# Another order of score, product and value units within a group of four heads

**Trace summary.** The page is one execution under the profiler, slowest core; times in us unless marked ns, Lnnn a source line. Parts: engine busy times, 40 slices in busy tenths (PEclk is TensorE's granted clock), DMA queues, the critical chain, the costliest instruction groups (busy, mean ns, idle before and its releaser), DMA issues.

```text
span 1937.0 us, 30817 instructions
## 1 busy us (share of the span) xinstructions
PE 1737.0 (90%) x10574; PEld 716.4 (37%) x10574; DVE 1371.4 (71%) x2373; ACT 1133.1 (58%) x2396; POOL 307.7 (16%) x407
## 2 busy tenths in 40 slices
PE   4599999998888898899868999999999999999886
PEld 2234444443333345565421222222222222222365
DVE  6577777777666625446598888888888888884386
ACT  3246666665444554233341777777777777777776
POOL 4100000002222124536440000000000000000265
PEclk9679999999888999999865999999999999999998
DMA  7645454432220011222242011111111111000000
GB/s 213 154 89 122 113 145 115 73 38 40 40 40 13 17 30 41 55 63 68 69 113 25 12 19 18 19 19 18 17 18 17 17 18 17 1 2 1 1 20 25
DMA packets 97576, 93.73 MB, mean 48 GB/s; under 512 B 47214, under 2 KB 75507, under 8 KB 95376
## 3 DMA queue, kind: packets, MB, share of 16 engines
q1 hardware_dynamic: 79872, 48.01, 15.5%
q0 software_dynamic: 9920, 37.87, 5.5%
q10 hardware_dynamic: 7632, 5.88, 1.1%
HBM read 48.03 MB, written 40.86 MB: 46 GB/s over the span
## 4 chain that ended last, share of the span: by engine, by line
PE 70%; DVE 13%; ACT 5%; issue 4%; POOL 3%; DMA 2%; ACTq 1%; another core or an unknown queue 1%; POOLq 0%; DVEq 0%; SPq 0%
PE ps L848 20%; PE ps L832 17%; PE ps L799 16%; DVE rowmax L1481 7%; PE ps L1028 3%; PE ps L1008 2%; PE ps L1000 2%; ACT probs L1221 2%; PE ps L864 2%; DMA k_parts<-Q 2%; PE ps L1018 2%; ACTq L1138 1%; PE ps L802 1%; PE ps L835 1%; PE ps L985 1%
## 5 line engine op out<-in xcount | busy, mean ns | idle before, releaser
L1481 DVE TENSOR_REDUCE rowmax<-ps 128x1 f32<-128x1024 f32 (+7 forms) x1024 | 974.9, 987 | 252.0 <-PE ps L802 123.2
L1221 ACT ACTIVATE probs<-ps 128x512 f32<-128x512 f32 (+3 forms) x1792 | 860.3, 556 | 386.0 <-PE ps L832 221.0
L799 PE MATMUL ps<-K,Q 72*128 72x512 bf16 (+3 forms) x1792 | 541.0, 376 | 55.9 <-DVE rowmax L1481 48.3
L832 PE MATMUL ps<-Q,K 75*128 75x512 bf16 (+3 forms) x1792 | 535.6, 361 | 14.7 <-ACT probs L1221 10.6
L848 PE MATMUL ps<-probs,V 128*9 128x512 f32 (+3 forms) x3584 | 445.2, 558 | 0.0
L832 PEld LDWEIGHTS ps<-Q,K 75*128 75x128 bf16 x1792 | 165.4, 98 | 371.9 <-ACT probs L1221 266.4
L799 PEld LDWEIGHTS ps<-K,Q 72*128 72x128 bf16 x1792 | 151.0, 99 | 357.5 <-DVE rowmax L1481 189.6
L580 POOL TENSOR_SCALAR rtmp<-mv 128x4 f32<-128x4 f32 x8 | 1.9, 232 | 806.1 <-DVE mv L1400 806.1
L1726 DVE TENSOR_TENSOR Q<-ps,Q 128x352 f32<-128x352 f32 x78 | 40.9, 524 | 114.2 <-ACT Q L1268 82.7
L802 PE MATMUL ps<-causal,identb 128*128 128x128 bf16 x512 | 116.6, 230 | 0.0
L848 PEld LDWEIGHTS ps<-probs,V 128*9 128x9 f32 x3584 | 60.7, 89 | 144.8 <-ACT probs L1221 76.8
(11 more groups left out here) (227 smaller groups left out, 1423.1 us busy)
## 6 DMA issues: line engine op xcount, KB each, us to landing
dispatch<-wg POOLq DMA_DIRECT2D x16, 1170.0 KB, 9.3
Q<-q_parts SPq DMA_DIRECT2D x288, 64.0 KB
K<-k_parts SPq DMA_DIRECT2D x144, 64.0 KB
q_parts<-Q POOLq DMA_DIRECT2D x16, 384.0 KB, 3.7
Q<-dispatch SPq DMA_DIRECT2D x78, 65.0 KB
probs<-returned SPq DMA_DIRECT2D x8, 512.0 KB, 4.0
k_parts<-Q POOLq DMA_DIRECT2D x8, 384.0 KB, 7.1
V<-v SPq DMA_DIRECT2D x16, 144.0 KB
```

What stands on the lines that cost most here:

```text
L799: last = pe.matmul(buf[:, c:e], Q[0:CROSS, slot, j, i * P:(i + 1) * P], K[0:CROSS, slot, kj, c:e], start=True, stop=not diag)
L832: last = pe.matmul(ps[:, bank, c:HALF], K[0:KROWS, q, kj, t * P:(t + 1) * P], Q[0:KROWS, q, j, h * HALF + c:(h + 1) * HALF], start=True, s ...
L1221: act.activation(probs[:, (4 * m + j) % PR, c:HALF], ps[:, B_BANKS[(4 * m + j) % 3], c:HALF], ACT.Exp, scale=SCALE).then_inc(sl["exp_done" ...
L1481: dve.tensor_reduce(rowmax[:, par, 8 * j + i:8 * j + i + 1], score_a(i % 2)[:, 0:hd.keys(i)], AX, ALU.max).then_inc(sl["max_done"], 1)
```

**Old kernel.**

| | us |
|---|---|
| time, median of 3 (range) | 1924.51 (1921.91 to 1930.03) |
| the profiled execution's own time | 1938.88 |
| span of the profiled execution | 1937.0 |
| TensorE busy | 1737.0 (90%) |
| VectorE busy | 1371.4 (71%) |
| ScalarE busy | 1133.1 (58%) |
| GpSimd busy | 307.7 (16%) |

**Reference program.**

```python
def _L0_attn_ref(h, Wqvk, Wo):          # D = 128, H = 16, HD = 8
    qvk = (h @ Wqvk).reshape(b, s, 3, H, HD)
    q, v, k = (qvk[:, :, 0], qvk[:, :, 1], qvk[:, :, 2])
    scores = jnp.einsum('bshi,bthi->bsth', q, k)
    scores = scores + mask[None, :, :, None]        # causal, s = 1024
    scores = scores / math.sqrt(d)
    weights = jax.nn.softmax(scores, axis=2)
    wv = jnp.einsum('bsth,bthi->bshi', weights, v).reshape(b, s, d)
    return wv @ Wo
...
x = x + _L0_attn_ref(_layernorm(x, axis=-1), L0_attn_Wqvk, L0_attn_Wo)
x = x + _L0_ffn_ref(_layernorm(x, axis=-1), ...)    # 8 experts, top 2
x = x + _L1_attn_ref(_layernorm(x, axis=-1), ...)
x = x + _L1_ffn_ref(_layernorm(x, axis=-1), ...)
```

**Modification.** One string is replaced, that of the first attention. It holds the same letters as often as before: 48 `b`, 32 `a`, 12 `p`, and `c`, `t`, `n`, `m`, `s`.

```diff
 ORDERS = [
-    "bbbbaabpaabbbabapabbbabbpbbbabapcabbbatbpnbababbabbapapaabbababbababbapbbbaabpbampsabbabbabbbappactn",
+    "bbbaabbabapababbabbbappabbababbabbabapbcabbabpbabababtppbnababbabbabbappababbabbababbpbmasbbbappcatn",
     "bbbbababbpbabbapbbababbpbabbabpbbababbpabbapbbababbpbbbapcabbtnbpbabbabbapbabbabbapabbbabpbbbababpmsbbbabapbabbbapapactn",
 ]
```

More of the change, by code:

```diff
@@ L150 @@
 ORDERS = [
-    "bbbbaabpaabbbabapabbbabbpbbbabapcabbbatbpnbababbabbapapaabbababbababbapbbbaabpbampsabbabbabbbappactn",
+    "bbbaabbabapababbabbbappabbababbabbabapbcabbabpbabababtppbnababbabbabbappababbababbabbpbmasbbbappcatn",
     "bbbbababbpbabbapbbababbpbabbabpbbababbpabbapbbababbpbbbapcabbtnbpbabbabbapbabbabbapabbbabpbbbababpmsbbbabapbabbbapapactn",
```

**Outcome.** Run time went down by 1.1%.

| | before | after |
|---|---|---|
| time, median (range) in us | 1923.21 (1921.65 to 1930.03) | 1903.24 (1894.01 to 1908.94) |
| ratio to before, with its 95% interval | | 0.9888 (0.9846 to 0.993) |
| span of the profiled execution | 1937.0 | 1892.1 |
| TensorE, VectorE, ScalarE busy | 1737.0, 1371.4, 1133.1 | 1724.8, 1376.0, 1134.4 |

The kernel is 20 us faster. That is faster by 1.1%, against a forecast of no change.

The account below looks back on a forecast made before the run. TensorE was taken as the bound in the first attention's early groups, with waits for row maxima behind VectorE's routing later. Sum: 1924.5 - 2 - 4 + 6, about 1925 us; range 1910 to 1944, 8 chances in 10.

Parts of the forecast that it names:

- The step on the early groups: First attention, early groups: TensorE is busy 98.95 of 100 us, so an order gives back 1 to 3 us over nine groups.
- The later groups: First attention, groups with VectorE's routing work: a fifth of the 22.5 us waited for row maxima goes, about 4 us.
- The reason given: Later groups: score units set more singly, eleven instead of eight before the seventeenth exponential product, compete less with full-width exponentials; about 4 us.
- The DMA of the negated maxima: End of a group: the next group's first product waits for this store into Q, some 0.4 us at 15 boundaries, 6 us.
- The landing: End of a group: arrival of the DMA's row in Q, which has about 2.6 us before the product needs it.
- The strongest way to faster: The DMA lands in time and half of the later groups' 22.5 us of waits goes: about 1911 us.
- The way to slower: The DMA takes 4 us to land, 1.4 us late at 15 boundaries: 21 us more, 1946 us.

**Why the prediction was wrong.**

The prediction was 1925 us, 1910 to 1944, with most of the chance on no change; the kernel took 1903.2 us where it took 1923.2 us before. In what follows a score unit is an `a` of the string, a product a `b`, a value unit a `p`, and a run is one or more value units side by side. The step on the early groups failed: that TensorE is the bound there, busy 98.95 of 100 us, and that an order can give back only about 1% of that stretch, 1 to 3 us over nine groups.

**The early groups: 2 us forecast, 9.0 us measured over seven groups.** A group fell from 32.28 to 30.99 us, 4%, while TensorE's busy share went from 98.95 to 99.35 of 100 us. The busy share hid the loss, since a matmul that waits for part of its input is shown as a longer one. The main cause of the 20 us is that TensorE loses less time around its value units in every group, and it has two parts. With the start of a group alone changed (the first value unit behind six products and four score units, `bbbaabbabap`, and no longer behind five and two, `bbbbaabpaab`), a group took 31.67 us and the kernel 5.7 us less: the first value unit no longer waits 0.56 us for exponentials. The other 0.68 us a group comes with the value units standing side by side, in eight runs instead of eleven. Between the trace with the new start alone and that of the new order, the value units and the gaps ahead of them take 0.61 us less a group, the size of three runs at 0.20 to 0.22 us. With the three pairs of the new order parted again, two by one unit and the first by moving one of its units up by five, a group took 32.94 us and the kernel 1926.6 us: the whole gain was gone. Parting cost 1.95 us a group, some 0.6 us of it for the runs and the rest for waits on exponentials and on row maxima. Of these waits, 0.46 us belong to the unit that was moved up, so this run shows what the three runs cost and that the places of these units matter, but not that a pair is needed in each. Pairs alone are not enough: with as many pairs in the old order, and letters shifted for them, a group took 33.68 us. There the eight runs saved their 0.6 us as well, and waits of 2.0 us more ate it up.

**The later groups: 4 us forecast, 14.1 us measured over seven groups.** Some 9 us of these are the 1.29 us of every group, if it holds there too, which no run shows; the new start alone gave 2.8 us there and not seven times its 0.61 us. The direction of the rest was right: the waits for row maxima fell, and by a third (22.5 to 15.2 us). The reason given, score units set more singly so that fewer compete with the exponentials, was not the one that counts. Four waits of 3.3 to 3.7 us, 14.0 us together, came from VectorE standing 4.3 us for the last of four row stores of GpSimd to land; in the new order they were 5.5 us together, as more work of TensorE stands between the two score units that this chain of 8.4 us is bound to. With two of the stores taken out of the chain in the old order, the waits fell to 0.7 to 1.0 us each and the four groups took 9.6 us less. That kernel was only 3.9 us faster (ratio 0.9983, 0.9964 to 1.0003), with 4.3 us lost again in the last of the seven groups, where the granted clock was 0.84 and not 0.94. In the new order the four groups gained 4.3 us beyond the 1.29 us each, where the waits fell by 8.5 us; the granted clock over these four groups was 0.90 before, 0.89 in the new order and 0.92 with the stores moved. This part is real and the smaller one.

**The DMA of the negated maxima: a loss of 6 us forecast, some 2.5 us measured.** The mechanism was read rightly, and the product waits. The landing was forecast at 3.0 us and measured at 2.93 us. But the way to the product was 2.76 us long and not 2.6 us, so the wait is 0.17 us a group and not 0.4 us, 2.5 us at 15 boundaries. The Trainium skill ("DMA: Bandwidth & Descriptors", "Anatomy of one DMA") gives about 2.0 us of fixed time for a DMA issued from GpSimd; the 24 KB of this one, issued from SyncE, were waited for until 2.93 us after its issue began. That is more, on another issuing engine, and here the measurement decides.

**The sum.** 23.1 us are seen between the second and the last copy of the maxima, and 20 us in the medians. The strongest way to faster in the prediction ended at 1911 us: it took half of the 22.5 us of waits named in the matmuls' rows as all that there was to gain, and left out what those rows show as busy time. The way to slower counted the forecast loss of 0.4 us twice: a landing of 4 us adds 1.0 us at 15 boundaries to the sum, 1940 us and not 1946.

What stays open: what each of the three pairs is worth by itself in the new order, why the later groups got only 2.8 us of the new start's 4.3 us, and what made the clock fall for longer in one group of the kernel with moved stores.

**What to carry to other kernels.**

Where TensorE shows 99% busy, compare the start-to-start times of like units, not the busy time: a value unit that took 1.54 us here and 0.98 us elsewhere hid a wait that only the row of its weight load named. Leave a consumer the time that its last input needs: 0.89 us from the start of the fourth product to the value unit was too short here, 1.3 us was enough. Or put a second consumer ahead of it, and look for places where TensorE changes between kinds of matmul, since each visit cost 0.22 us here; but move such units only with the trace beside it, as each of three kernels that set more of them in pairs within the old order had longer groups than the same kernel without these pairs. When work is bound to numbered steps of another loop, an order changes how much time lies between the steps, and so which latencies are covered.

**What the runs showed of the hardware that was not expected.**

- TensorE loses 0.10 us on entering and 0.12 us on leaving a run of matmuls with nine output columns and float32 inputs among matmuls of 128 columns in bfloat16: 0.98 us for the eight matmuls of a unit of 512 columns alone, 1.84 us for sixteen in a row. The type is not the reason: next to float32 turns of 128 output columns the unit takes 0.98 us too, and the turn ahead of it 0.58 instead of 0.44 us.
- Indirect row stores issued by GpSimd one behind the other start 1.26 to 1.36 us apart, and the last is landed for VectorE 2.4 us after its issue began (526.40 to 528.78 us, 520.20 to 522.59 us).
- A DMA of 24 KB within the on-chip memory kept its reader waiting until 2.93 us after its issue began.
- In two kernels with the same work in it, the granted clock of one group was 0.94 and 0.84, and the group took 40.0 and 44.3 us. The waits of TensorE ahead of the fall were the same, 0.63 and 0.47 us.
